# Delta rule stage: all sequences prepared before the first inversion, 32-row diagonal blocks inverted for four sequences at a time

**Profile.** The page is one execution under the profiler, slowest core; times in us unless marked ns, Lnnn a source line. Parts: engine busy times, 40 slices in busy tenths (PEclk is TensorE's granted clock), DMA queues, the critical chain, the costliest instruction groups (busy, mean ns, idle before and its releaser), DMA issues. The chain is left out here.

```text
span 1454.3 us, 19327 instructions
## 1 busy us (share of the span) xinstructions
PE 1029.8 (71%) x6125; PEld 790.0 (54%) x6125; DVE 797.1 (55%) x2093; ACT 505.0 (35%) x1205; POOL 490.8 (34%) x756
## 2 busy tenths in 40 slices
PE   3189999973947899886494726655257999894366
PEld 3057777762735677675273624423037888783244
DVE  6823232234447567554447578778723644426887
ACT  2145544421423766673142423237100111012232
POOL 2312222213633223221362033320455554603333
PEclk8679999985979999997696969868557999895697
DMA  2090000010110000000111000000032233110000
GB/s 65 27 281 2 1 1 2 1 30 22 48 44 1 1 1 1 1 1 30 41 47 42 1 1 1 0 1 0 23 87 64 64 96 95 50 34 0 1 8 22
DMA packets 80194, 45.01 MB, mean 31 GB/s; under 512 B 29984, under 2 KB 73248, under 8 KB 79968
## 3 DMA queue, kind: packets, MB, share of 16 engines
q1 hardware_dynamic: 77152, 37.75, 9.6%
q0 software_dynamic: 2944, 6.04, 1.7%
HBM read 31.27 MB, written 12.49 MB: 30 GB/s over the span
## 5 line engine op out<-in xcount | busy, mean ns | idle before, releaser
L823 POOL TENSOR_SCALAR_AFFINE_SELECT cha_pr<-cha_pr 128x256 f32<-128x256 f32 x128 | 52.5, 411 | 171.9 <-ACT cha_pr L971 171.9
L1213 POOL TENSOR_TENSOR at_qkT<-at_part 128x512 f32<-128x512 f32 x48 | 60.9, 1270 | 143.7 <-DVE at_part L1280 143.7
L1017 DVE RECIPROCAL cha_rden<-cha_ps_o 128x4 f32<-128x4 f32 x64 | 11.7, 183 | 157.6 <-PE cha_ps_o L888 157.6
L1308 DVE TENSOR_REDUCE at_negm<-at_ps_s 128x1 f32<-128x256 f32 (+1 forms) x144 | 45.9, 360 | 79.6 <-PE at_ps_s L1159 74.3
L1238 ACT ACTIVATE at_pr<-at_ps_s,at_negm 128x256 f32<-128x256 f32 (+1 forms) x144 | 60.1, 424 | 78.1 <-DVE at_negm L1308 58.4
L971 ACT ACTIVATE cha_pr<-cha_ps_s 128x384 f32<-128x384 f32 x128 | 62.3, 487 | 48.5 <-PE cha_ps_s L870 48.4
L2007 PEld LDWEIGHTS dlr_ps_x<-dlr_inverse,dlr_LTm 128*128 128x128 f32 x384 | 56.9, 229 | 30.3 <-DMA dlr_inverse<-inverse_planes 23.0
L2007 PE MATMUL dlr_ps_x<-dlr_inverse,dlr_LTm 128*128 128x128 f32 x384 | 59.2, 315 | 18.6 <-DMA dlr_inverse<-inverse_planes 18.6
L2179 DVE TENSOR_TENSOR dlr_inverse<-dlr_ps_m,dlr_inverse 128x512 f32<-128x512 f32 x32 | 22.0, 689 | 85.0 <-PE dlr_ps_m L2022 84.9
L1155 PE MATMUL at_ps_s<-at_qkT 128*128 128x256 f32 (+1 forms) x288 | 67.7, 345 | 0.0
L886 PE MATMUL cha_ps_o<-cha_V,cha_pr 128*128 128x128 f32 x256 | 63.5, 330 | 2.2 <-POOL cha_pr L823 2.2
(11 more groups left out here) (432 smaller groups left out, 2998.1 us busy)
## 6 DMA issues: line engine op xcount, KB each, us to landing
dlr_inverse<-inverse_planes SPq DMA_DIRECT2D x32, 256.0 KB, 4.1
dlr_spread<-decay_rows SPq DMA_DIRECT2D x16, 256.0 KB, 4.4
lt_planes<-all_xnT SPq DMA_DIRECT2D x16, 256.0 KB, 5.2
early_W<-in_L_ffn_W SPq DMA_DIRECT2D x1, 2048.0 KB, 11.2
early_b<-in_L_ffn_b SPq DMA_DIRECT2D x1, 2048.0 KB, 15.7
x_rows<-all_xn SPq DMA_DIRECT2D x8, 256.0 KB, 2.3
moe_xs<-y_rows SPq DMA_DIRECT2D x8, 256.0 KB, 3.7
inverse_planes<-all_zeros SPq DMA_DIRECT2D x1, 1032.0 KB, 11.3
```

The lines of the kernel that those rows point to most:

```text
L823: nc.gpsimd.affine_select(out=diag, in_=diag, compare_op=ALU.is_ge, fill=0.0, base=0, pattern=[[0, 2], [1, P]], channel_multiplier=-1).the ...
L1213: nc.gpsimd.tensor_tensor(qkT[:, b % NBUF, 2 * c:2 * c + u, :].rearrange("p u t -> p (u t)"), part[:, i % 2, 0, 0:u * T], part[:, i % 2, 1 ...
L1308: ins = nc.vector.tensor_reduce(negm[:, k, j:j + 1], ps_s[:, i % 2, span(j)], AX, ALU.max, negate=True)
```

**Old kernel.**

| | us |
|---|---|
| time, median of 3 runs (lowest, highest) | 1460.89 (1452.16, 1462.39) |
| the profiled execution | 1456.0 |
| its span in the profile | 1454.3 |
| PE busy over the span | 1029.8 (71%) |
| DVE busy | 797.1 (55%) |
| ACT busy | 505.0 (35%) |
| POOL busy | 490.8 (34%) |

**Reference program.**

```python
def _step(S, inp):
    q_t, k_t, v_t, g_t, b_t = inp
    S = S * jnp.exp(g_t)[..., None, None]
    v_eff = (v_t - jnp.einsum('bhk,bhkv->bhv', k_t, S)) * b_t[..., None]
    S = S + k_t[..., None] * v_eff[..., None, :]
    o_t = jnp.einsum('bhk,bhkv->bhv', q_t, S)
    return (S, o_t)
...
o = o * jax.lax.rsqrt(jnp.mean(o * o, -1, keepdims=True) + EPS) * norm_w
o = o * g_out * jax.nn.sigmoid(g_out)
return x + o.reshape(B, T, DV) @ Wo
```

**Change tried.** The diagonal blocks grow from 16x16 to 32x32 (`FIRST` 4 to 5), so that two doubling levels are left of three, and GpSimd inverts the blocks of four sequences in one pass over 128 partitions, twice. All 16 chunks are prepared first; then inversion of sequence q and the solve of q-1 run by step. The products are made by head on the 32 rows of its keys, without the spreading mask. The masks of the doubling levels go: the full L is read back from device memory with the inverse, and ScalarE copies only the blocks wanted. The planes in device memory are 16 chunks' worth instead of two, and the clearing of them grows eightfold, from 4 to 32 planes for each head. The addition of the normed input to x moves to the block before.

```diff
-                 g.zeros[:].unsqueeze(1).to_broadcast([P, 4 * DH_, P + 1])).then_inc(g.inverse_cleared, 16)
+                 g.zeros[:].unsqueeze(1).to_broadcast([P, 2 * NT * DH_, P + 1])).then_inc(g.inverse_cleared, 16)
...
+            nc.gpsimd.tensor_tensor(g.x[:], g.x[:], g.xn[:], ALU.add)
...
-    FIRST, LEVELS = 4, 7
+    FIRST, LEVELS = 5, 7
...
+    BATCH = 4
+    BATCHES = SEQS // BATCH
...
+        SPREADS = 3
+        spread = s.sb("spread", [P, SPREADS, W])
+        DTS, LTS = 2, 4
+        DT = s.sb("DT", [P, DTS, DH_, P])
+        LT = g.xnT[:].rearrange("p (c h t) -> p c h t", c=LTS, h=DH_)
+
+        RING = 3
+        lower = s.sb("lower", [P, RING, 2, DH_, P])
+        AT = s.sb("AT", [P, SEQS, 2, DH_, P])
+        inverse = s.sb("inverse", [P, RING, 2, 2 * W + PAD])
+
+        SB = 2 * NBLK * DH_
+        NB = BATCH * SB
+        block_LT = s.sb("block_LT", [NB, BATCHES, BS, BS])
+        block_M, block_MT = (g.xn[:].rearrange("p n d -> p (n d)")[:, k * BS * BS:(k + 1) * BS * BS].rearrange("p (t j) -> p t j", t=BS)
+                             for k in range(2))
         outer = s.sb("outer", [NB, BS * BS // 4])
...
-        X = s.sb("X", [P, 2, GROWN, DH_, P])
-        kd = s.sb("kd", [P, 4, P])
+        X = d.q[:].rearrange("p (c l h) t -> p c l h t", c=2, l=GROWN)
+        kd = d.k
-        ps_t = s.ps("ps_t", [P, 512])
-        ps_g = s.ps("ps_g", [P, 512])
-        ps_x = s.ps("ps_x", [P, 2, 512])
-        ps_m = s.ps("ps_m", [P, 2, 2, DH_ * half])
-        ps_u = s.ps("ps_u", [P, 2, VC])
-        ps_o = s.ps("ps_o", [P, 2, VC])
-        (zeroed, x_zeroed, chain, turned, t3_ready, sel_ready, products, lt_ready, masked, eliminated, blocks_ready, x_made, x_ready,
+        ps_g = s.ps("ps_g", [P, DH_, 512])
+        ps_t = s.ps("ps_t", [P, 2, 512])
+        ps_x = ps_g[:, 0:2, :]
+        ps_m = ps_g[:, 2:4, :].rearrange("p c (k x) -> p c k x", k=2)
+        ps_u, ps_o = (ps_t[:, k, :].rearrange("p (a v) -> p a v", a=2) for k in range(2))
...
+            def load_inverse(p):
+                for c in range(2):
+                    if p >= RING:
+                        sp.wait_ge(u_made, 2 * (p - RING) + c + 1)
+                    sp.dma_start(lower[:, p % RING, c], planes(g.lt_planes, lt_plane(p, c), DH_)).then_inc(inverse_in[p % RING][c], 16)
+                    for k, to in enumerate((M(p, c), MT(p, c))):
+                        sp.dma_start(to, planes(g.inverse_planes, inverse_plane(p, k, c), DH_)).then_inc(inverse_in[p % RING][c], 16)
+
+            for n in range(SPREADS):
+                load_spread(n)
+            for n in range(2 * SEQS):
+                p, c = divmod(n, 2)
+                sp.wait_ge(decayed, 2 * n + 1)
+                sp.dma_start(planes(g.lt_planes, lt_plane(p, c), DH_), LT[:, n % LTS]).then_inc(lt_out[n], 16)
+                if n + SPREADS < 2 * SEQS:
+                    load_spread(n + SPREADS)
+                if c:
+                    sp.wait_ge(lt_out[n - 1], 16)
+                    sp.wait_ge(lt_out[n], 16)
+                    at = p % BATCH * SB
+                    sp.dma_start(block_LT[at:at + SB, p // BATCH], diagonals(g.lt_planes, lt_plane(p, 0), 2 * DH_)).then_inc(blocks_in[p // BATCH], 16)
             sp.wait_ge(g.inverse_cleared, 16)
+            for b in range(BATCHES):
+                mine = range(b * BATCH, (b + 1) * BATCH)
+                sp.wait_ge(blocks_ready, b + 1)
+                for p in mine:
+                    at = p % BATCH * SB
+                    for k, blocks in enumerate((block_M, block_MT)):
+                        sp.dma_start(diagonals(g.inverse_planes, inverse_plane(p, k, 0), 2 * DH_), blocks[at:at + SB]).then_inc(blocks_out[p], 16)
+                for p in mine:
+                    sp.wait_ge(blocks_out[p], 32)
+                    load_inverse(p)
...
-            def mask(n):
-                p, c = divmod(n, 2)
-                pool.wait_ge(lt_ready, 2 * n + 1)
-                for lvl in range(FIRST, LEVELS):
-                    if p >= 2:
-                        pool.wait_ge(x_made, step_of(p - 2, lvl, c) + 1)
-                    mask = d.level_mask[:, (lvl - FIRST) * half:(lvl - FIRST + 1) * half].rearrange("p (m b) -> p m b", b=1 << lvl).unsqueeze(1)
-                    nc.gpsimd.tensor_tensor(halves4(LTm[:, p % 2, c, lvl - FIRST], lvl, 1), halves4(LT[:, c], lvl, 1),
-                                            mask.to_broadcast([P, DH_, half >> lvl, 1 << lvl]), ALU.mult).then_inc(masked, 1)
-
-            def eliminate(p):
-
-                if p:
-                    pool.wait_ge(blocks_out, 32 * p)
-                link(nc.gpsimd.tensor_copy(block_M, block_ident[:]))
-                pool.wait_ge(blocks_in, 16 * (p + 1))
+            for b in range(BATCHES):
+                if b:
+                    for p in range((b - 1) * BATCH, b * BATCH):
+                        pool.wait_ge(blocks_out[p], 32)
+                link(nc.gpsimd.memset(block_M, 0.0))
+                link(nc.gpsimd.affine_select(out=block_M, in_=block_M, compare_op=ALU.not_equal, fill=1.0,
+                                             base=0, pattern=[[1, BS], [-1, BS]], channel_multiplier=0))
+                pool.wait_ge(blocks_in[b], 16 * BATCH)
                 for row in range(BS - 1):
                     below, wide = BS - 1 - row, row + 1
-                    factor = block_LT[:, row, row + 1:].unsqueeze(2).to_broadcast([NB, below, wide])
+                    factor = block_LT[:, b, row, row + 1:].unsqueeze(2).to_broadcast([NB, below, wide])
                     final = block_M[:, row, 0:wide].unsqueeze(1).to_broadcast([NB, below, wide])
                     product = outer[:, 0:below * wide].rearrange("p (t j) -> p t j", j=wide)
                     link(nc.gpsimd.tensor_tensor(product, factor, final, ALU.mult))
...
                     link(nc.gpsimd.tensor_tensor(rows, rows, product, ALU.subtract))
                 nc.gpsimd.tensor_copy(block_MT, block_M.rearrange("p t s -> p s t")).then_inc(blocks_ready, 1)
...
+            def products_of(n):
+
+                p, c = divmod(n, 2)
+                pe.wait_ge(t3_ready, n + 1)
                 if n:
-                    pe.wait_ge(t3_ready, n)
-                for m, src in enumerate((d.q, d.k, d.kb)):
-                    ins = nc.tensor.transpose(ps_t[:, m * P:(m + 1) * P], src[:, n, :], g.ident[:])
-                ins.then_inc(turned, 1)
-
-            def product(n, m):
-
-                p, c = divmod(n, 2)
-                pe.wait_ge(sel_ready, 2 * n + m + 1)
-                if 2 * n + m:
-                    pe.wait_ge(lt_ready, 2 * n + m)
-                nc.tensor.matmul(ps_g[:], lhsT=T3(p, c)[:, 1, :], rhs=flat(sel[:, c, m]), start=True, stop=True).then_inc(products, 1)
+                    pe.wait_ge(decayed, 2 * n)
+                for m, src in enumerate((2, 0)):
+                    for h in range(DH_):
+                        k = slice(h * HK_, (h + 1) * HK_)
+                        nc.tensor.matmul(ps_g[:, h, m * P:(m + 1) * P], lhsT=T3(p, c)[k, 1, :], rhs=T3(p, c)[k, src, :],
+                                         start=True, stop=True).then_inc(products, 1)
             def below(q, lvl, c):
                 i = step_of(q, lvl, c)
                 if lvl == FIRST:
-                    pe.wait_ge(inverse_in[q % 3][c], 32 * (q // 3 + 1))
+                    pe.wait_ge(inverse_in[q % RING][c], 48 * (q // RING + 1))
                 else:
                     pe.wait_ge(gain_added, i - 1)
-                pe.wait_ge(masked, (2 * q + c) * GROWN + lvl - FIRST + 1)
                 for h in range(DH_):
-                    ins = nc.tensor.matmul(ps_x[:, c, h * P:(h + 1) * P], lhsT=LTm[:, q % 2, c, lvl - FIRST, h, :],
+                    ins = nc.tensor.matmul(ps_x[:, c, h * P:(h + 1) * P], lhsT=lower[:, q % RING, c, h, :],
                                            rhs=M(q, c)[:, h, :], start=True, stop=True)
...
+            turn(0)
+            turn(1)
+            for n in range(2 * SEQS):
+                products_of(n)
+                if n + 2 < 2 * SEQS:
+                    turn(n + 2)
+            pe.wait_ge(decayed, 4 * SEQS)
+            pe.wait_ge(t3_ready, 2 * SEQS)
+            for step in range(SEQS + 2):
+                q, r, last = step, step - 1, step - 2
+                invert, finish = q < SEQS, 0 <= r < SEQS
+                if invert:
+                    below(q, FIRST, 0)
+                    below(q, FIRST, 1)
+                if last >= 0:
+                    output(last, 1)
+                if finish:
+                    solve(r, 0)
+                if invert:
+                    gain(q, FIRST, 0)
+                    gain(q, FIRST, 1)
+                if finish:
+                    output(r, 0)
+                if invert:
+                    below(q, FIRST + 1, 0)
+                    below(q, FIRST + 1, 1)
+                if finish:
+                    read_state(r)
+                if invert:
```

(134 more changed lines are left out.)

147 lines of the change are left out of this document (34 added, 113 removed).

**Effect.** The edit saved 5.0% of the run time.

The changed kernel takes 1386.53 us (median of 4 runs, 1383.53 to 1387.39) against 1459.54 us before: a ratio of 0.9503, with a 95% interval from 0.9465 to 0.9542, so 73 us less. The forecast was 1439 us with a range down to 1418 us.

The account below looks back on a forecast made before the run. TensorE's work was taken to set the pace of the steps. Eight shorter steps give 93 us, the longer front costs 66 us and the clock's rise 5 us: 22 us saved, 1439 us, range 1418 to 1468 us.

Parts of the forecast that it names:

- the front: Ahead of the first doubling level: added chunks 28 us, elimination 32 us and transfers 6 us, 66 us more in all.
- a slow TensorE clock after the pause: TensorE's clock has to rise again after its pause ahead of the steps; 5 us set against the saving.
- TensorE sets the pace in the stage before: Doubling steps of the kernel before: TensorE's groups fill each of eight steps of about 28.6 us almost without idle time.
- A step falls to about 17 us: Eight steps, less one doubling level and the spread products on TensorE: from 28.6 us each, 93 us less in all.
- The small products on 32 rows cost about the same as the wide ones: Chunk preparation, moved ahead of the steps: small products cost about what the spread products did, twice 21.1 us.
- 4.7 us a chunk in front: Preparation before the first elimination: six more chunks at about 4.7 us (products, then two decays), 28 us.
- The elimination, 45 us a pass: GpSimd, 31 rows of two instructions at 0.58 us, with gaps and transposing copy 45 us, against about 13 us before.
- The transfers: Ahead of the first doubling level: eight block transfers instead of two and a third plane to load, some 6 us more.
- The masks on GpSimd off the path: The dropped masks of the doubling levels, 33.0 us on GpSimd, were not on the path.
- The second pass just ahead of its turn: GpSimd's second batch of four sequences is ready at 1206 us, just ahead of its turn at 1214 us.
- The other side (GpSimd at 65 us a pass, steps at 20 us): Front adds 86 us, steps give back 69, second batch 5 us late: about 1483 us; slower by over 1% had 0.15.

**Why the prediction was wrong.**

The direction was right, and so was the kind of trade: a longer front against shorter steps. The prediction came to 22 us saved and the kernel saved 73 us. Of the missing 51 us, 29 lie in the steps (121.6 us against 93), 16 in the front (49.8 us against 66), and 5 were set aside for a slow TensorE clock after the pause, part of which did occur but is inside the measured steps.

**The main cause of the measured outcome.** The steps between the first and the last doubling product fell from 226.2 to 104.6 us, and the longer front took back 49.8 us. Before, each step was held by two things of nearly the same length. One was a circle through device memory and GpSimd for each sequence (L out, blocks in, a 14 us elimination, blocks out, planes back), 28 to 32 us round in the middle of the stage, 29.0 us on average; the other was TensorE's order, which needs about 26 us with the waits that the interleaved preparation puts into it (26.3 us a step were measured with the elimination cut to one row). With one doubling level left out alone the kernel lost 18.8 us of its time, with the elimination cut to one row alone 35.5 us, with both 71.1 us, more than the 54.3 us of the two together. The change takes away both at once: the elimination leaves the steps in two wide passes, and the level and the preparation leave TensorE's order. In the run with both the span from the first to the last doubling product was 156.6 us, 69.6 us under the kernel before; the other 52.0 us down to 104.6 us go to the preparation, which no longer shares the steps. A middle step of that run is 20.2 us long. The preparation puts 3.7 us of wide products, 1.0 us of transposes and a wait of 1.7 us into it, and without these it would be 13.8 us, which is the step of the changed kernel. That share is read from the two traces; moving the preparation alone was not run. The granted clock of TensorE rose with the change, from 0.86 to 0.98 between the first and the last doubling product, and no run holds it fixed. As an estimate from these two figures, the 104.6 us would be 119 us at 0.86, so at most 15 of the 121.6 us hang on the clock. It rose as TensorE's waits went.

**"TensorE sets the pace in the stage before": wrong, and the step that failed.** The prediction took the step before, about 29 us, for TensorE's own work. It was read off TensorE's busy groups, which fill the stage. Twice the product instructions in the elimination, with TensorE's work unchanged, made the kernel 36.6 us slower; one level less for TensorE made it only 18.8 us faster. TensorE's busy time carried the loss inside it: 202.0 us busy, at a granted clock of 0.86. The step was read as a sum of work where it was a circle of transfers and GpSimd's elimination, 29.0 us round. The weight loads tell it better: they were busy for 182.3 of the 226.2 us (81%) before and for 102.4 of 104.6 us (98%) after. The Trainium skill, Perfetto Trace Analysis, section Identifying the Most-Contended Engine, says just this, that matmul busy time is a poor measure of TensorE's headroom and the share of its weight loads a better one; the two traces agree.

**"A step falls to about 17 us": too long by a quarter.** The steps are 13.8 us. The estimate took the busy time of one level, 56 us, and of the wide products, 42 us, off a step of 28.6 us; that leaves 16.3 us, and the transposes, which it let leave the steps too, were not taken off. It treated all that was left as TensorE's work, where it held a wait of 1.7 us for VectorE, the part of the circle that TensorE's work did not fill, and instructions at a granted clock of 0.86. The start-to-start distance is 0.111 us for one instruction of 64 or 128 columns at the full clock; about 112 of these and six wide ones make the 13.8 us, and 48 more cost 5.4 us a step when they were added. The step as priced in the prediction gave 93 us back for eight steps, while the trace has 121.6 us.

**"The small products on 32 rows cost about the same as the wide ones", with 4.7 us a chunk in front: wrong.** The eight products of a chunk take 1.24 us at about half the clock, and a chunk takes 3.2 us in the front (L stored from 1048.5 to 1096.2 us for 16 chunks). TensorE waits there, and VectorE is the busiest engine, for 21.4 of 27.0 us. Six more chunks cost 12.6 us instead of 28 us. Another 3.1 us, which the prediction did not have, are a later start of the stage: the addition moved ahead of it held up VectorE.

**The elimination, 45 us a pass: right.** It took 43.4 us and, with VectorE mostly quiet, 38.7 us. The prediction priced it at 32 us more than before, and 30.2 us were measured. The transfers were put at 6 us more and took 3.9 us. The first doubling product was forecast for 1146 us and came at 1130.1 us, of which 12.3 us are the chunks with the later start (15.7 us against 28), 1.8 us the elimination and 2.1 us the transfers.

**The masks on GpSimd off the path: right, as far as the trace shows.** Ahead of its eight eliminations GpSimd stood idle for 52.7 us in the kernel before until the blocks came, so the masks were done by then. No run left out the masks alone.

**The second pass just ahead of its turn: right, with room.** Its blocks leave at 1167.9 us, the fifth sequence, the first that needs them, starts at 1183.1 us, and TensorE is busy for 29.2 of 30 us between 1160 and 1190 us.

**The other side (GpSimd at 65 us a pass, steps at 20 us): neither happened.** That passes can come too late shows in the run with passes of two sequences instead of four: TensorE then waited 50.4 us for planes, and the profiled span was 41.2 us longer than that of the changed kernel.

**What to carry to other kernels.**

When one engine looks 90% busy in a pipelined stage, follow one item's transfers from its first store to the next item's first store: if that circle is as long as the step, lighter work on the busy engine buys little (about 2 us a step here for what later cost 5.4 us). Two limits of nearly the same length have to go together, and the gains add up to more than their parts. Count a step of TensorE by the start-to-start distance of its instructions, not by their durations, and collect work for GpSimd until all 128 partitions are full before sending it through device memory.

**What the runs showed of the hardware.**

**Products on 32 rows overlap.** TensorE's line in the front of the changed kernel (start, us, count), with the granted clock at 0.53 in this stretch:

```profile
1061.64 1.24 PE L1984 MATMUL dlr_ps_g<-dlr_T_second 32*128 32x128 f32 x16 [1.48 <-DVE dlr_AT L2151]
1062.81 0.47 PE L1972 MATMUL dlr_ps_t<-all_ident,dl_q 128*128 128x128 f32 x1
1063.08 0.42 PE L1972 MATMUL dlr_ps_t<-all_ident,dl_k 128*128 128x128 f32 x1
1063.29 0.42 PE L1972 MATMUL dlr_ps_t<-all_ident,dl_kb 128*128 128x128 f32 x1
```

Sixteen instructions of eight products, each of 128 columns, take 1.24 us, though a single one is shown with about 0.42 us. The transposes behind them, of as many columns on all 128 rows, start 0.21 to 0.27 us apart, at which sixteen would take some 3.5 us, an estimate. The operands lie in four groups of 32 rows, one per head, and the results in four separate stretches of PSUM. The Trainium skill, TensorEngine Tiling (Array Packing), section Key Properties, says that tiles operate independently, so that different ones can load weights and multiply in parallel; the trace agrees, with a factor of about 2.8 of the 4 that the page's table gives as the most for a dimension of 32 or less.

**GpSimd takes as long on 64 partitions as on 128.** From the first product of a pass of 31 rows to its blocks' way out it is 38.5 us on 64 partitions (1111.05 to 1149.57 us) and 38.7 us on 128 (1129.26 to 1167.94 us), both with VectorE lightly used.

**GpSimd next to VectorE.** In the changed kernel, an instruction of the first pass beside a scan of VectorE, and one of the same shape after VectorE has stopped:

```profile
1085.02 1.24 DVE L2142 TENSOR_TENSOR_SCAN dlr_DT<-dlr_spread,all_d_ident 128x512 f32<-128x512 f32 x1 [1.26 <-DMA dlr_spread<-decay_rows]
...
1085.26 1.38 POOL L1962 TENSOR_TENSOR all_xn<-all_xn,dlr_outer 128x192 f32<-128x192 f32 x1
```

```profile
1110.16 0.58 POOL L1962 TENSOR_TENSOR all_xn<-all_xn,dlr_outer 128x192 f32<-128x192 f32 x1
```

The same 192 elements take 1.38 us in the first case and 0.58 us in the second. The Trainium skill, GPSIMD Engine Reference, section Specifications, lists GpSimd's memory interfaces as shared with VectorE, with contention from VectorE instructions that have two inputs in SBUF; the scan has two such inputs, and the trace agrees, with 0.8 us for one scan of 1.24 us. Five instructions of the first pass are stretched like this, to 1.2 to 1.4 us, which is most of the difference between the passes of 43.4 and 38.7 us.

**VectorE next to GpSimd.** It goes the other way round too. The addition of the normed input to x, which the change moves ahead of the stage, and VectorE's instruction that starts with it; below, the same VectorE instruction in the kernel before:

```profile
1008.58 4.49 POOL L1742 TENSOR_TENSOR all_x<-all_x,all_xn 128x2048 f32<-128x2048 f32 x1 [40.83 <-POOLq L69]
...
1008.59 4.56 DVE L1769 TENSOR_TENSOR dld_z<-dl_logits,all_d_dt_bias 128x64 f32<-128x64 f32 x1 [2.58 <-PEq L69]
```

```profile
1009.20 0.23 DVE L1768 TENSOR_TENSOR dld_z<-dl_logits,all_d_dt_bias 128x64 f32<-128x64 f32 x1 [2.57 <-PEq L69]
```

With 64 elements and two inputs in SBUF it takes 4.56 us beside GpSimd's instruction, as long as that one, and 0.23 us without. This is the later start of the stage: from the first product of the block ahead (966.5 us, before 967.1 us) to the copy of the decays (1029.7 us, before 1026.6 us) it is 63.2 instead of 59.5 us. At its old place, behind the stage, the addition stretched a VectorE instruction of the same kind to 3.58 us, which takes 0.22 us in the changed kernel, so the move gives back most of what it costs.
